# First stage of an attention kernel in five parts of rows instead of one pass

**Profiler page.** One profiled execution on the slowest core, in us unless ns is written; L12 is line 12 of the kernel. 1 busy time (PEld: TensorE's weight loads), 2 busy tenths in 40 slices (PEclk: granted clock), 3 DMA queues, 4 the chain that ended last, 5 costly groups with the idle time before them and its releaser, 6 DMA issues. The chain is left out here.

```text
span 3264.2 us, 90131 instructions
## 1 busy us (share of the span) xinstructions
PE 3085.2 (95%) x33536; PEld 1753.2 (54%) x33536; DVE 2935.1 (90%) x5181; ACT 1929.5 (59%) x3380; POOL 157.2 (5%) x301
## 2 busy tenths in 40 slices
PE   2799999999999999999999999999997998799999
PEld 1344455555555554555555545555554443688887
DVE  4799999999999998999999989999996665999996
ACT  2566666666666666666666666666664222555554
POOL 1122100000000000000000000000000000111110
PEclk9799999999999999999999999999998999899999
DMA  8999943334334333433433343333332342788885
GB/s 227 236 223 226 260 159 127 126 127 153 123 121 150 127 125 127 140 126 127 146 135 126 126 141 126 123 121 126 126 126 62 103 119 80 159 181 180 185 179 124
DMA packets 312482, 474.96 MB, mean 146 GB/s; under 512 B 184384, under 2 KB 225344, under 8 KB 282688
## 3 DMA queue, kind: packets, MB, share of 16 engines
q1 hardware_dynamic: 280000, 389.61, 37.7%
q0 software_dynamic: 31696, 81.81, 12.8%
q10 hardware_dynamic: 688, 2.10, 0.2%
HBM read 406.32 MB, written 67.11 MB: 145 GB/s over the span
## 5 line engine op out<-in xcount | busy, mean ns | idle before, releaser
L553 ACT ACTIVATE pr<-pr,nmax 128x1024 f32<-128x1024 f32 x1024 | 1168.6, 1142 | 642.0 <-DVE nmax L507 638.8
L673 DVE CUSTOM_DVE_ANT_0 pr<-ps,mask 128x1024 f32<-128x1024 f32 x1024 | 1213.1, 1222 | 73.4 <-PE ps L371 64.5
L371 PE MATMUL ps<-k_st,q_st 64*32 64x512 f32 x16384 | 1007.6, 600 | 43.4 <-issue 33.1
L504 DVE STREAM_TRANSPOSE pr<-pr 128x768 f32<-128x768 f32 x1024 | 982.4, 966 | 0.6 <-ACT pr L553 0.6
L429 PE MATMUL po<-pr,v_st 128*64 128x256 f32 x6144 | 741.4, 383 | 0.3 <-DVE rden L514 0.3
L429 PEld LDWEIGHTS po<-pr,v_st 128*64 128x64 f32 x6144 | 407.6, 137 | 209.7 <-issue 42.8
L396 PEld LDWEIGHTS pt<-ident,pr 128*128 128x128 f32 x2048 | 215.0, 141 | 432.2 <-ACT pr L553 425.4
L371 PEld LDWEIGHTS ps<-k_st,q_st 64*32 64x32 f32 x16384 | 269.0, 105 | 328.8 <-issue 291.0
L1085 PE MATMUL p_o<-y_hi,keep_t 128*128 128x512 f32 x1024 | 399.9, 390 | 33.8 <-ACT keep_t L1043 33.8
L1085 PE MATMUL p_o<-y_lo,keep_t 128*128 128x512 f32 x1024 | 399.5, 390 | 0.0
L396 PE MATMUL pt<-ident,pr 128*128 128x128 f32 x2048 | 336.6, 287 | 0.9 <-ACT pt_sb L560 0.7
(11 more groups left out here) (75 smaller groups left out, 1602.7 us busy)
## 6 DMA issues: line engine op xcount, KB each, us to landing
mask<-mask_scr SPq DMA_DIRECT2D x224, 1024.0 KB, 5.0
weights<-in_adj POOLq DMA_DIRECT2D x128, 256.0 KB, 7.5
mask_scr<-mask SPq DMA_DIRECT2D x64, 512.0 KB, 5.0
weights<-mask_scr POOLq DMA_DIRECT2D x128, 256.0 KB, 6.3
q_st<-q_scr SPq DMA_DIRECT2D x256, 64.0 KB, 4.4
xs<-in_x SPq DMA_DIRECT2D x4, 2048.0 KB, 28.0
q_scr<-qt SPq DMA_DIRECT2D x32, 256.0 KB, 7.2
att_scr<-att_sb SPq DMA_DIRECT2D x128, 64.0 KB, 4.6
```

Source lines behind the costliest of these rows:

```text
L371: last = pe.matmul(ps[QT * r:QT * r + QT, m, half, :], q_st[dims, a, QT * j:QT * j + QT], c.k_st[e][dims, r, :], start=True, stop=True)
L504: dve.transpose(columns, columns).then_inc(s_xt, 1)
L553: act.activation(pr[a][:, j, :], pr[a][:, j, :], ACT.Exp, bias=nmax[:, (k - 1) % 2, m:m + 1], accum_out=rsum[:, a, j:j + 1]).then_inc(s_ex ...
L673: return dve.tensor_tensor_reduce(out=out, in0=scores, in1=mask, scale=1.0, scalar=LOWEST, op0=ALU.add, op1=ALU.max, accum_out=top)
```

**Timings so far.**

| | us |
|---|---|
| median of three runs | 3268.25 (3267.85 to 3269.21) |
| the profiled execution: its time | 3265.85 |
| its span | 3264.2 |
| TensorE busy | 3085.2 (95%) |
| VectorE busy | 2935.1 (90%) |
| ScalarE busy | 1929.5 (59%) |

**Computes.**

```python
def _layernorm(x, axis=-1, eps=1e-5):
    m = jnp.mean(x, axis=axis, keepdims=True)
    v = jnp.var(x, axis=axis, keepdims=True)
    return (x - m) / jnp.sqrt(v + eps)
...
# layer 0
h = jnp.maximum(_layernorm(x), 0.0)
q = h.reshape(n, 8, 64).transpose(1, 0, 2) * 64 ** -0.5     # k and vv from x2 and v
scores = jnp.einsum('hnd,hmd->hnm', q, k)
scores = jnp.where(adj > 0, scores, -9e15)
out = jnp.einsum('hnm,hmd->hnd', softmax(scores), vv)
x = x + out.transpose(1, 0, 2).reshape(n, -1)
# layer 1
h = jnp.maximum(_layernorm(x), 0.0)
keep = (adj > 0) & (jnp.cumsum(adj > 0, axis=1) <= 64)
nb_mean = (keep @ h) / jnp.maximum(keep.sum(axis=1, keepdims=True), 1.0)
x = x + leaky_relu(h @ W_line.T + b_line) + leaky_relu(nb_mean @ W_nb.T + b_nb)
```

**Patch.** The 32 tiles are split into five parts of 4, 4, 8, 8 and 8 tiles. The chain of statistics and factors is run for each part, and VectorE runs that of the next part before it copies the odd tiles of the present one; ScalarE takes the square root of the next part in the middle of the present one. The loads of keys and values move from ScalarE's queue to SyncE's, behind those of x. The first loads of adj wait until the fourth part of x is there. The conversions to masks, spread over the loop before, stand at its end: four beside the last four odd tiles, two behind them.

```diff
--- before.py
+++ after.py
@@ -164,8 +164,8 @@
     def sem(name):
         return ctx.enter_context(nc.semaphore(name))
 
-    LG = 4
-    XG = NB // LG
+    GROUPS = [(0, 4), (4, 8), (8, 16), (16, 24), (24, NB)]
+    LG = len(GROUPS)
     HP = H // 2
     xs = sb("xs", [P, NB, D], F32)
     stats = sb("stats", [P, NB, 6], F32)
@@ -197,9 +197,13 @@
     with nc.Block() as block:
         @block.sync
         def _(sp):
-            rows = x.rearrange("(g t p) c -> g p t c", g=LG, p=P)
-            for g in range(LG):
-                sp.dma_start(xs[:, g * XG:(g + 1) * XG, :], rows[g]).then_inc(s_x[g], 16)
+            rows = x.rearrange("(t p) c -> p t c", p=P)
+            for g, (first, end) in enumerate(GROUPS):
+                sp.dma_start(xs[:, first:end, :], rows[:, first:end, :]).then_inc(s_x[g], 16)
+            for half in range(2):
+                sp.dma_start(c.k_st[0][half * DH:(half + 1) * DH], key_halves(x2t, slice(0, DH))[half])\
+                    .then_inc(s_k0, 16)
+            sp.dma_start(c.v_st[0][:, :, :], v[0]).then_inc(s_v0, 16)
             steps = q_scr.rearrange("(g e j) d n -> j e d g n", e=2, j=SPH)
             for j in range(SPH):
                 for e in range(RB):
@@ -212,42 +216,57 @@
 
         @block.vector
         def _(dve):
-            for t in range(NB):
-                if t % XG == 0:
-                    dve.wait_ge(s_x[t // XG], 16)
-                dve.bn_stats(stats[:, t, :], xs[:, t, :]).then_inc(s_stats, 1)
-            for t in range(NB):
-                dve.wait_ge(s_stats, t + 1)
-                dve.bn_aggr(mv[:, t, :], stats[:, t, :]).then_inc(s_ln, 1)
-            dve.wait_ge(s_ln, NB)
-            dve.tensor_scalar(var, mv[:, :, 1], EPS, None, ALU.add).then_inc(s_var, 1)
-            dve.wait_ge(s_std, 1)
-            refine_rstd(dve, var, std, rstd, tmp, tmp2, s_ln, NB)
-
-            dve.tensor_scalar(scale, rstd, DH ** -0.5, None, ALU.mult).then_inc(s_ln, 1)
-            dve.wait_ge(s_ln, NB + 6)
-            dve.scalar_tensor_tensor(shift, mv[:, :, 0], -1.0, scale, ALU.mult, ALU.mult).then_inc(s_scale, 1)
-            for t in range(1, NB, 2):
-                m = (t - 3) // 4
-                if t % 4 == 3 and m < 2 * PRE_MASKS:
-                    masks.convert(dve, 0, m // 2, m % 2)
-                copied(dve, t)
+            def factors(g):
+
+                first, end = GROUPS[g]
+                cols = slice(first, end)
+                done = end + 6 * g
+                dve.wait_ge(s_x[g], 16)
+                for t in range(first, end):
+                    dve.bn_stats(stats[:, t, :], xs[:, t, :]).then_inc(s_stats, 1)
+                for t in range(first, end):
+                    dve.wait_ge(s_stats, t + 1)
+                    dve.bn_aggr(mv[:, t, :], stats[:, t, :]).then_inc(s_ln, 1)
+                dve.wait_ge(s_ln, done)
+                dve.tensor_scalar(var[:, cols], mv[:, cols, 1], EPS, None, ALU.add).then_inc(s_var, 1)
+                dve.wait_ge(s_std, g + 1)
+                refine_rstd(dve, var[:, cols], std[:, cols], rstd[:, cols], tmp[:, cols], tmp2[:, cols], s_ln, done)
+                dve.tensor_scalar(scale[:, cols], rstd[:, cols], DH ** -0.5, None, ALU.mult).then_inc(s_ln, 1)
+                dve.wait_ge(s_ln, done + 6)
+                dve.scalar_tensor_tensor(shift[:, cols], mv[:, cols, 0], -1.0, scale[:, cols], ALU.mult, ALU.mult)\
+                    .then_inc(s_scale, 1)
+
+            factors(0)
+            for g, (first, end) in enumerate(GROUPS):
+                if g + 1 < LG:
+                    factors(g + 1)
+                for t in range(first + 1, end, 2):
+                    copied(dve, t)
+                    if t >= NB - 2 * 4:
+                        m = (t - (NB - 2 * 4)) // 2
+                        masks.convert(dve, 0, m // 2, m % 2)
+            for m in range(4, 2 * PRE_MASKS):
+                masks.convert(dve, 0, m // 2, m % 2)
 
         @block.scalar
         def _(act):
-            for half in range(2):
-                act.dma_start(c.k_st[0][half * DH:(half + 1) * DH], key_halves(x2t, slice(0, DH))[half])\
-                    .then_inc(s_k0, 16)
-            act.dma_start(c.v_st[0][:, :, :], v[0]).then_inc(s_v0, 16)
-            act.wait_ge(s_var, 1)
-            act.activation(std, var, ACT.Sqrt).then_inc(s_std, 1)
-            act.wait_ge(s_scale, 1)
-            for t in range(NB):
-                ge(act, s_ht, t - 1)
-                act.activation(hd[:, t % 2, :], xs[:, t, :], ACT.Relu, bias=shift[:, t:t + 1],
-                               scale=scale[:, t:t + 1]).then_inc(s_h, 1)
-                if t % 2 == 1:
-                    copied(act, t - 1)
+            def deviations(g):
+
+                cols = slice(*GROUPS[g])
+                act.wait_ge(s_var, g + 1)
+                act.activation(std[:, cols], var[:, cols], ACT.Sqrt).then_inc(s_std, 1)
+
+            deviations(0)
+            for g, (first, end) in enumerate(GROUPS):
+                act.wait_ge(s_scale, g + 1)
+                for t in range(first, end):
+                    ge(act, s_ht, t - 1)
+                    act.activation(hd[:, t % 2, :], xs[:, t, :], ACT.Relu, bias=shift[:, t:t + 1],
+                                   scale=scale[:, t:t + 1]).then_inc(s_h, 1)
+                    if t % 2 == 1:
+                        copied(act, t - 1)
+                    if t == (first + end) // 2 - 1 and g + 1 < LG:
+                        deviations(g + 1)
 
         @block.tensor
         def _(pe):
@@ -267,8 +286,6 @@
             pool.affine_select(out=c.ident[:, :], in_=c.ident[:, :], compare_op=ALU.not_equal, fill=1.0,
                                base=0, pattern=[[-1, P]], channel_multiplier=1).then_inc(c.s_ident, 1)
 
-            for t in range(2):
-                masks.load(pool, adj, t, t)
             pool.memset(c.fold[:, :], 0.0).then_inc(c.s_ident, 1)
             pool.memset(c.side[:, :], 0.0).then_inc(c.s_ident, 1)
             quarters = [c.side[:, QT * g:QT * g + QT] for g in (0, 2, 3)]
@@ -278,8 +295,9 @@
                 pool.wait_ge(c.s_ident, 4 + n)
                 pool.affine_select(out=tile, in_=tile, compare_op=ALU.not_equal, fill=1.0,
                                    base=base, pattern=[[-1, width]], channel_multiplier=1).then_inc(c.s_ident, 1)
-            for t in range(2, PRE_MASKS + 2):
-                pool.wait_ge(masks.s_conv, 2 * (t - 1))
+            pool.wait_ge(s_x[LG - 2], 16)
+            for t in range(PRE_MASKS + 2):
+                ge(pool, masks.s_conv, 2 * (t - 1))
                 masks.load(pool, adj, t, t)
             pool.wait_ge(s_k0, 32)
             pool.wait_ge(s_v0, 16)
```

**Outcome.** Run time stayed within half a per cent, up by 0.15%.

The change made the kernel slightly slower: 3272.99 us median (3269.74 to 3287.82, 22 runs) against 3268.55 us (3265.71 to 3272.09, 22 runs) of the kernel before on the same chip, a ratio of 1.0015 with a 95% interval of 1.0008 to 1.0021.

A forecast was written before the change was run, and what follows sets the result against it. The first stage was taken as a serial head, bound by VectorE after the change: last copy at about 68 us instead of 95, attention 21 to 26 us earlier, some given back, 22 us in all: 3246 us, range 3238 to 3256.

The forecast's parts named there:

- two of these loads run into the start of attention: End of the first stage: two loads of adj run into attention's start, where the DMA share is 1.01 later on.
- VectorE becomes the limit: First stage: VectorE limits, 4.85 us statistics and about 3 us small operations per 8 tiles; last copy about 68 us.
- about 75 us for the stage's transfers: First stage: its transfers, about 75 us of full DMA engines by estimate, now almost fill the stage.
- the forecast of 21 to 26 us: End of the first stage: attention begins at 75 to 80 us, 21 to 26 us earlier than before.
- an earlier end of the first stage is kept to the end of the kernel: After the first stage: VectorE is busy 19.86 of 20 us, so what the head loses the end should lose too.
- The forecast's other side: Stores behind adj loads, low TensorE clock, attention's first head starved for masks: all gain lost, 3276 us; chance of slower 0.02.

**Why the prediction was wrong.**

The prediction was 3246 us, 22 us faster than before; the kernel took 3272.99 against 3268.55 us.

**The main cause: transfers that were taken to run into the next stage had to end in this one.** The change pinned the conversions of the masks to the last four pairs of tiles. A load of adj waits for the conversion that frees its raw buffer, so the third, fourth and fifth tile were loaded one behind the other from 77.5 us on, when the other work was nearly over (last copy at 80.9 us). The prediction said that two of these loads run into the start of attention. They did not: DRAIN, GpSimd's closing instruction of the stage, ended only after its last load had landed (101.0 us, the drain's end at 101.8), and the loads kept back the last stores of queries on the same DMA engines until 97.9 us. So the stage ended at 102.5 us against 100.9 before, though the last copy came 14.1 us earlier. The prediction had the stage's end 7 to 12 us behind the last copy; it was 21.7 us. Of these, some 4 us are the drain alone and the rest mostly the late stores (an estimate: 0.6 us behind the last store, as before, the stage would have ended near 98.5 us). With only the issue of those two loads moved behind the stage's end, the stage ended at 89.6 us and the kernel took 3263.4 us; with the conversions spread over earlier tiles alone it ended at 93.0 us and took 3263.5 us. Either way 9.5 us or more come back, and the measured loss turns into a gain (ratio 0.9983 to the kernel before, 0.9974 to 0.9993, in both).

**The step "VectorE becomes the limit" missed a wait.** The last copy was put at 68 us and came at 80.9 us. What was costed held: the first Relu started at 11.3 us against 10, eight tiles' statistics took 4.83 us, and from their start to the part's last factor 7.3 us passed against about 8. Not costed was ScalarE's wait of 18.4 us for the first stores of queries, issued at 19.4 us and landed from 44.5 us on, behind x, keys and values in one queue and beside two tiles of adj on the same DMA engines. The queue's order is not the root of it: with keys and values back on the other queue the wait was 11.9 us, but x's last part came 8 us later, and the stage ended only 2.5 us earlier (3270.8 us).

**The DMA engines' work in the stage was taken too small.** The prediction took about 75 us for the stage's transfers, gave no rows for it, and then treated VectorE as the limit. The busy share of the 16 DMA engines, summed over the first 100 us, is 85.4 us before and 88.4 us after; as full engines read about 1.07 in this profile, that is 80 to 83 us in which they can do nothing else. The kernel before, with its stage of 100.9 us, so had some 18 to 21 us of room, less at the start and for the last store, and the forecast of 21 to 26 us was more than all of it. What was missed is about the two loads of adj that were taken to lie outside: with them moved out, besides the two edits of the next sentence, the share sums to 77 us. With masks converted earlier and keys and values on ScalarE's queue the stage still took 91.7 us; it fell to 83.0 us only when two of the loads had left it, and then the kernel took 3253.1 us, 15.6 us less than the kernel before beside it.

**That an earlier end of the first stage is kept to the end of the kernel** was right as far as the last stage: its first scan comes 2585.4 to 2586.4 us after VectorE's 33rd masking operation in all eight traces. But the last stage then took 1.9 to 8.0 us more than before in every changed kernel that was profiled, which the prediction did not have.

**The forecast's other side** had 3276 us through stores behind loads of adj, a low clock and masks that come too late. The first happened. Masks were not missed: from the stage's end to the 33rd masking operation passed 84.5 us against 85.9 before, and from there to the last stage 2585.9 us against 2586.0. The granted clock was 0.50 (1.2 GHz) in the tail, where TensorE had next to nothing to do, and 0.75 in 100 to 140 us against 0.71 before, so it took nothing away there. That 3276 us lies near the measured 3273 is therefore chance in the main.

**What stays open.** By the two profiles the 4.4 us between the medians are not in the first stage. The last stage begins within 0.2 us of the same moment in both and is 8.0 us longer after (499.5 against 491.4), 5.5 us of it before its third scan, where a load of mask tiles lands later beside the transposing transfers, and the rest before its fifth. Whether the move of keys and values to SyncE's queue has a part in it is not settled: with that alone added to the kernel before, the time was 3267.2 us and the last stage 5.2 us longer, but with the move undone in the changed kernel the last stage was 7.0 us longer too. In all seven other kernels the profiled last stage took 493.3 to 499.5 us, longer than before's 491.4; but that is one execution of each, and before's was a quick one (3265.85 us, with a median of 3268.55). What sets these few microseconds was not found.

**What to carry to other kernels.**

When a stage's work is pulled forward, look at what its last transfers wait for: a load behind a conversion moves to wherever the conversion is put, and a stage's end may wait for loads that nothing in the stage uses. Sum the DMA share over the stage first; here that sum, and not the longest engine, came close to being the floor. If a transfer serves the next stage, issue it there.

**What the runs showed of the hardware.**

GpSimd's DRAIN at the end of the first stage ended 0.5 to 0.9 us after its last load had landed, in eight traces of eight, though no semaphore of the program asked for it; it lasted 10.0 to 13.7 us. Where no transfer of GpSimd's was under way, at a later stage's end, it lasted 0.39 us. That two loads of adj, moved beside attention's first loads of queries, delayed the first masking operation by only 1.9 us (7.2 us from the stage's end in place of 5.3) was not expected either: the same loads had cost 12.9 us at the stage's end. By the 33rd masking operation 3.7 of the 12.9 us were gone again.
